# A two-layer kernel on eight cores: loads, weights, tables and wave chain of the front rebuilt, and the interleaved work placed anew

## Chip, cores and metric

The kernel runs on all 8 cores of one Trainium2 chip, each core on its own share of the output, with no exchange between them. The metric is device time in microseconds of the slowest core.

## The reference, cut to what matters

`x` is (32 samples, 64 channels, 1024 positions). Two layers follow each other, each a "condition" (a mix along one axis) and a quantized product along the positions, added to its input:

```python
# layer 0
h  = einsum('bct,bcd->bdt', x, weights[condition])       # 64 x 64 matrix chosen by the sample
w0 = (six_bit_codes(qweight) - zero_point) * scale       # (1024, 1024), 3 words hold 4 codes
x  = x + einsum('bsk,nk->bsn', h, w0) + bias
# layer 1
u  = x * (arange(1024) < length[:, None])                # per-sample mask
K  = 2 * Re( einsum('hn,hnl->hl', Cs, exp(dtA * arange(1024))) )   # one kernel per channel
y  = (causal convolution of u with K) + u * D;  y = y * mask
w_l = take_along_axis(lut4, low 4 bits of the code);  w_h = take_along_axis(lut8, all 8 bits)
x  = x + where(norm(y) > 64, y @ w_h.T, y @ w_l.T) + bias
```

The codes of layer 1 come as bit planes (plane p holds bit p of 32 weights per word).

## The kernel before, in words

A core has 16 of the 64 channels (512 rows: channel, sample) and 512 of the 1024 output positions of layer 1. Its work has four stages, and one job that is cut into 44 units and laid between them:

- **Mix.** `mix(j)` (L788), j = 0 to 3, multiplies one quad of four blocks of `x` (2 MB, four loads of 512 KB: `xin` for even j, a part of `w1` for odd j) by the block-diagonal `wbd`. ScalarE copies the result out (`rows_of_h`, L664), TensorE transposes it (`turn`, L798), ScalarE writes its high part (`high_of_h`, L676) and VectorE its low part (`low_of_h`, L1121). `wbd` is made by an indirect load of the chosen rows (GpSimd, L355), a store to DRAM (`w_dram`, L288) and a strided load back (L294).
- **Layer 0's product.** 16 tiles (`TILES`; L843, a tile is 16 matmuls of 128 columns by 256). Its weights are `q_t`: VectorE takes the codes out of the words (`unpack`, L1019: four operations of 512 elements for each of four pieces), ScalarE turns them into fp32r (`convert`, L593). Each tile is scaled and added to `x1t` on VectorE (L1143), after ScalarE (`zero_points`, L689) and GpSimd (`add`, L487) have added the zero points and the bias; GpSimd then masks it into `x1m` (L510). Two PSUM banks alternate, so tile n waits for the addition of tile n-2.
- **Convolution.** Four groups of four channels (L878). The kernels' wave chain (`par`, `waves`, `e_long`, `e_short`; GpSimd L404 to L481, VectorE L1034, ScalarE `exps` and `wave`) gives 16 kernels of 1024 values through one small product (`make_kernels`, L779); they go to `kpad` in DRAM, and SyncE loads each back as a Toeplitz block (`strips`, `spare`; L335), 128 shifted rows, each in 8 pieces of 512 bytes.
- **Layer 1's product.** `w_hi`, `w_lo` and `xc` (L911), 8 products of 24 matmuls, then the choice and the output (L1187, L1191).
- **The units: layer 1's weights by a table product.** 128 groups of 4 output positions in 11 chunks (the first of 8 groups, the others of 12). For each chunk VectorE makes the matches of the low 5 bits (`matches`, L948) and a one-hot matrix (`spread`, L968, eight operations), and GpSimd a block-diagonal table (`block_diag`, L364: three operations for each chunk, from `lutc`, the table in three bf16 parts). A unit (`unit`, L756; 4 for each chunk) is 72 matmuls of 128 by 36 columns (L768; 48 in the first chunk), three selections on VectorE (L1002), and two copies on ScalarE (`store`, L618). Two pairs of PSUM banks alternate, so unit v waits for the copies of unit v-2.

The low bit words of chunks from 1 on are made once: VectorE forms all 16 combinations of four planes (`four_bits`, L931), they are stored to DRAM (`four_dram`, L582) and loaded back for each chunk (`load_lo`, L540).

The order of the work is written out by hand, the same for all engines, by the table `AFTER` (L241): how many units follow each stage. Before, it is

```python
AFTER = {"start": 2, "mix0": 2, "mix1": 3, "turned": 2}
AFTER |= {f"ffn{n}": 1 for n in range(NT)}
AFTER |= {f"conv{q}{h}": 1 if h == "a" else (1, 2, 1, 3)[q] for q in range(GROUPS) for h in "ab"}
```

so 9 units stand ahead of the first tile, 16 among the tiles, 11 in the convolution and 8 in layer 1's product. SyncE's queue issues over thirty small and large loads one after the other (L259 to L310): ten small ones, then the `w_dram` store, quad 0, `wbd`, the first piece of raw codes (`raw`), eight more small constants (L298), quad 1 and the other pieces. ScalarE's queue issues the bit words.

## Time and profile before

| | us |
|---|---|
| median of 3 runs (280.59 to 282.95) | 280.94 |
| the profiled execution's own time | 279.06 |
| its span, slowest core (core 2 of 8) | 277.3 |
| spans of the 8 cores | 267.2 to 277.3 |
| TensorE busy (79% of the span) | 219.1 |
| VectorE busy (55%) | 153.5 |
| GpSimd busy (38%) | 106.0 |
| ScalarE busy (27%) | 75.0 |

The span runs from a core's first to its last instruction; the execution's own time is 1.8 us longer. Busy times overlap between engines. TensorE's weight loads are counted apart (PEld). A name such as `ps<-bd,onehot` gives what is written and what is read, and L768 is a line of the kernel. "Idle before" is the time in which the engine had nothing to run ahead of the instruction, with what ended it. "issue" is time in which it waited for nothing that the profile shows.

### The profile page before, as it was taken

The page shows a single profiled execution, that of the slowest core. Times are in us where ns is not written, and L with a number is a line of the kernel's source. Part 1 is how long each engine was busy: PE and PEld are TensorE (multiplying, and loading weights), DVE is VectorE, ACT ScalarE, POOL GpSimd, SP SyncE. Part 2 cuts the span into 40 slices and gives each one's busy share as a digit, 9 for nine tenths or more (in the row PEclk, how much of TensorE's full clock was granted, in tenths as well). Part 3 has the DMA queues.
Part 4 walks back from the last instruction along what each step waited for, and adds up shares of the span by engine and source line. Part 5 has one row for each costly group of instructions (what it writes and reads, how often), then busy time and mean ns, then how long its engine had stood idle before and what let it go on. Part 6 is the DMA issues. An engine that isn't in the chain of part 4 may idle for free.

```text
span 277.3 us, 9198 instructions; the slowest of 8 cores (267.2 to 277.3 us)
## 1 busy us (share of the span) xinstructions
PE 219.1 (79%) x4074; PEld 176.5 (64%) x4074; DVE 153.5 (55%) x343; ACT 75.0 (27%) x185; POOL 106.0 (38%) x127
## 2 busy tenths in 40 slices
PE   0040550767598979999999999499998999999994
PEld 0040050366578879999995657336478788888884
DVE  4860667763837435868588664444359585223102
ACT  2304056186634241131311061300532401013000
POOL 2426161965393218284646009000306950002400
PEclk9999995757599979999999999969999999999999
DMA  6899769499630194552624942940100001001011
GB/s 151 228 214 251 180 177 340 184 321 251 229 74 1 37 278 133 110 156 73 156 80 73 276 117 40 236 111 2 51 32 5 22 5 38 5 0 40 0 40 38
DMA packets 34087, 32.95 MB, mean 119 GB/s; under 512 B 6064, under 2 KB 31040, under 8 KB 33792
## 3 DMA queue, kind: packets, MB, share of 16 engines
q1 hardware_dynamic: 27184, 24.76, 31.9%
q10 hardware_dynamic: 6816, 7.47, 11.1%
q8 instruction: 32, 0.52, 0.8%
q0 software_dynamic: 48, 0.13, 0.1%
q14 instruction: 7, 0.06, 0.1%
HBM read 30.06 MB, written 2.30 MB: 117 GB/s over the span
## 4 chain that ended last, share of the span: by engine, by line
PE 60%; DVE 10%; issue 9%; DMA 9%; POOL 4%; POOLq 4%; ACT 1%; ACTq 1%; DVEq 1%; SPq 1%
PE ps L768 17%; PE ps L911 15%; PE ps L878 13%; PE ps L843 10%; DMA four_dram<-fours 3%; DMA lo_words<-four_dram 3%; DVE y_sb L1166 3%; DMA bitsel<-in_bitsel 2%; DVE ps L1002 2%; DVE onehot L984 1%; PE ps L794 1%; POOLq L418 1%; PE ps L887 1%; PE ps L812 1%; POOL bd L371 1%
## 5 line engine op out<-in xcount | busy, mean ns | idle before, releaser
L768 PE MATMUL ps<-bd,onehot 128*128 128x36 bf16 x3072 | 85.7, 180 | 30.2 <-DVE onehot L986 16.9
L768 PEld LDWEIGHTS ps<-bd,onehot 128*128 128x128 fp8e4 x3072 | 82.3, 97 | 39.4 <-issue 33.0
L1002 DVE COPY_PREDICATED ps<-hi_words,ps 128x384 f32<-128x384 uint8 (+1 forms) x132 | 51.2, 388 | 36.2 <-PE ps L768 29.3
L627 ACT ACTIVATE w<-ps 128x96 f32<-128x96 f32 (+1 forms) x88 | 16.8, 245 | 125.2 <-DVE ps L1002 124.1
L911 PE MATMUL ps<-xc,w_hi 128*128 128x512 f32 (+1 forms) x144 | 42.9, 373 | 0.0
L371 POOL TENSOR_TENSOR bd<-lutc,own_bf 128x432 bf16<-128x432 bf16 (+1 forms) x33 | 29.8, 931 | 25.9 <-PE ps L768 22.9
L843 PE MATMUL ps<-ht,q_t 128*128 128x256 f32 x256 | 36.7, 299 | 0.0
L520 POOL TENSOR_TENSOR w_lo<-w,w_hi 128x1024 fp32r<-128x1024 f32 x8 | 19.1, 2421 | 44.0 <-ACT w_hi L649 44.0
L878 PE MATMUL ps<-strips,x1m 128*32 128x512 f32 (+3 forms) x336 | 34.7, 506 | 0.2 <-POOL x1m L510 0.2
L843 PEld LDWEIGHTS ps<-ht,q_t 128*128 128x128 f32 x256 | 33.8, 203 | 0.0
L911 PEld LDWEIGHTS ps<-xc,w_hi 128*128 128x128 f32 x144 | 26.1, 189 | 4.4 <-issue 0.2
L911 PE MATMUL ps<-xc,w_lo 128*128 128x512 f32 (+1 forms) x72 | 26.3, 366 | 0.0
L492 POOL TENSOR_TENSOR x1t<-x1t,added 128x256 f32<-128x256 f32 x16 | 12.1, 760 | 27.6 <-ACT added L694 27.6
L984 DVE TENSOR_SCALAR onehot<-lo_words 128x768 uint16<-128x768 uint16 x70 | 22.1, 386 | 0.8
L878 PEld LDWEIGHTS ps<-strips,x1m 128*32 128x32 f32 x336 | 12.1, 113 | 14.5 <-issue 13.1
L1166 DVE TENSOR_TENSOR y_sb<-ps,mask_row 128x1024 f32<-128x1024 f32 x4 | 7.6, 1900 | 18.7 <-PE ps L878 18.7
L510 POOL TENSOR_TENSOR x1m<-x1t,mask_in 128x256 f32<-128x256 f32 x16 | 12.4, 777 | 9.1 <-DVE x1t L1143 9.1
L1143 DVE SCALAR_TENSOR_TENSOR x1t<-ps,chan,x1t 128x256 f32<-128x256 f32 x16 | 11.0, 688 | 7.4 <-PE ps L843 5.5
L911 PEld LDWEIGHTS ps<-xc,w_lo 128*128 128x128 f32 x72 | 13.6, 189 | 2.1 <-issue 0.2
L1187 DVE COPY_PREDICATED ps<-mask,ps 128x512 f32<-128x512 int32 (+1 forms) x5 | 2.9, 590 | 21.0 <-PE ps L911 21.0
L794 PE MATMUL ps<-xin,wbd 128*32 128x512 f32 x32 | 5.6, 829 | 11.1 <-DMA wbd<-w_dram 11.1
L957 DVE SCALAR_TENSOR_TENSOR lo_words<-lo_words,code_mask 128x384 int32<-128x384 int32 x10 | 8.7, 869 | 7.9 <-DMA lo_words<-four_dram 7.9
(129 smaller groups left out, 202.1 us busy)
## 6 DMA issues: line engine op xcount, KB each, us to landing
strips<-kpad SPq DMA_DIRECT2D x14, 512.0 KB, 6.0
xin<-in_x SPq DMA_DIRECT2D x8, 512.0 KB, 11.0
w<-in_x SPq DMA_DIRECT2D x8, 512.0 KB, 11.1
raw<-in_q SPq DMA_DIRECT2D x4, 768.0 KB, 10.6
x1t<-in_xt SPq DMA_DIRECT2D x2, 1024.0 KB, 7.1
lo_words<-in_lo_top ACTq DMA_DIRECT2D x10, 192.0 KB, 6.5
lo_words<-four_dram ACTq DMA_DIRECT2D x10, 192.0 KB, 8.3
hi_words<-in_hi ACTq DMA_DIRECT2D x10, 144.0 KB, 6.7
```

What stands on the lines that cost most here:

```text
L371: last = g.tensor_tensor(bd[c % 2][:, part, 0:n, :].rearrange("p k (a l) -> p k a l", a=GO), lutc[:, part, g0:g0 + n, :].unsqueeze(2).to_b ...
L492: g.tensor_tensor(rows_of(n), rows_of(n), added[n % 2][:], ALU.add).then_inc(xb_ok, 1)
L510: g.tensor_tensor(x1m[:, :, k, h * HB:(h + 1) * HB], rows_of(n), mask_in[:, k, h * HB:(h + 1) * HB].unsqueeze(1).to_broadcast([P, D, HB]), ...
L520: g.tensor_tensor(w_lo[:, l, :, s], w1[:, l, :, s], hi.bitcast(F32), ALU.subtract).then_inc(wlo_ok, 1)
L627: last = a.activation(w1[:, l, t:t + 2, s], view[:, :, :, leaf], ACT.Copy)
L768: last = mm(ps[:, 4 + 2 * u + i, k * GO * LW:(k + 1) * GO * LW], onehot[c % 2][:, k, t + i, :], bd[c % 2][:, part, k, :], start=(part == 0 ...
L843: last = mm(ps[:, 2 + n % 2, 0:HR], q_t[:, t, k * P:(k + 1) * P], ht[part][:, t, h * HR:(h + 1) * HR], start=(t == 0 and part == 0), stop= ...
L878: last = mm(banks(0)[32 * i:32 * i + 32, a:b], x1m[:, TOGETHER * q + i, j, :], blocks, start=(j == 0), stop=(b == (j + 1) * P))
L911: last = mm(y, weights, x[:, t, rows], start=(t == 0 and n == 0), stop=(t == KT - 1 and n == 2))
L984: last = ts(o, src, 6 - b, 0x4040, ALU.logical_shift_left, ALU.bitwise_and)
L1002: last = v.copy_predicated(view[:, :, :, 0:w], masks[:, l].unsqueeze(3).to_broadcast([P, 2, k, w]), view[:, :, :, w:2 * w])
L1166: tt(y_sb[:].rearrange("p (k s q) -> p k q s", s=8, q=16), banks(0).rearrange("p (k q s) -> p k q s", s=8, q=16), mask_row[:].rearrange("p ...
```

## The change

1. **Loads.** The small constants are packed by the host into two arrays, `small_all` (704 bytes a partition) and `const_all`, so SyncE issues two loads for eighteen. The first piece of the table (`lut_rest`) goes to ScalarE's queue, and is now 20 groups, not 8.
2. **`wbd`.** The gather, the store and the load back go. `wtab` (16 sets by 1024) is loaded whole, VectorE makes a one-hot matrix of the samples' sets (`chosen`), 32 small matmuls choose, two ScalarE copies place the result.
3. **Tables on ScalarE.** `block_diag` moves from GpSimd (3 operations of 432) to ScalarE (4 copies of 3 x 12 x 9 elements with a per-partition scale); the table's rests move to VectorE.
4. **The wave chain** moves from GpSimd to VectorE in pieces between the tiles; only the 16-column arithmetic (`weights_of_waves`) stays on GpSimd. The kernels are made at tile 12 (before: ahead of tile 2). GpSimd's masks (`x1m`) go to VectorE too.
5. **Raw codes** are loaded into `q_t`'s own place and unpacked there as 16-bit halves by two operations of 1024 and 3072; `convert` is one ScalarE operation of 2048 for each piece. Tiles 0 to 3 need only pieces 0 and 2.
6. **Bit words.** Chunks 0, 1 and 2 take all five planes directly (`lo_direct`, 640 + 960 + 960 KB) and five operations of VectorE for each; `four_bits` and its store come at tile 2. `hi_words` has three buffers.
7. **Columns.** `q_t`, `strips` and `w_hi` are laid out by tile, so each partition's row of a Toeplitz block is one run of 4 KB (before: 8 runs of 512 bytes), and at most three of the first eight loads are out at a time.
8. **Order.** Tiles go half by half, the mixes 2 and 3 follow tiles 3 and 7 (before: 0 and 2). `x1t`'s first half is loaded ahead of the raw pieces 1 and 3. 8 units stand ahead of the first tile, 18 among the tiles, 11 in the convolution (some between its blocks) and 7 in layer 1's product.

The core of the diff:

```diff
-TILES = [(h, k) for h in range(2) for k in range(KT // 2)] + [(h, k) for k in range(KT // 2, KT) for h in range(2)]
+TILES = [(h, k) for h in range(2) for k in range(KT)]
-MIX_AFTER, TURN_AFTER = {0: 2, 2: 3}, {1: 2, 3: 3}
+MIX_AFTER = {3: 2, 7: 3}
+TURN_AFTER = {5: 2, 7: 3}
+UNITS_UP_TO_TILES = (2, 4, 1, 1, 0)
+UNITS_AFTER_TILE = (0, 0, 1, 0, 2, 1, 0, 1, 0, 2, 0, 2, 1, 5, 1, 2)
+UNITS_IN_CONV = ((1, 0, 2, 0), (1, 0, 1, 1), (0, 0, 2, 0), (0, 0, 1, 2))
+MASKS_BEHIND = (0, 0, 0, 0, 0, 0, 0, 6, 1, 0, 0, 0, 1, 2, 0, 3)
+KERNELS_AT = 12
...
 # SyncE
+            sp.dma_start(small_all[:], ins["small_all"]).then_inc(ld_small, 16)
+            sp.dma_start(wtab[:], ins["wtab"]).then_inc(ld_wtab, 16)
             load_quad(0)
+            sp.dma_start(lut_rest[:, LUT_PIECES[1]], ins["lut"][:, LUT_PIECES[1]]).then_inc(ld_lut1, 16)
+            sp.dma_start(const_all[:], ins["const_all"]).then_inc(ld_const, 16)
             load_raw(0)
+            load_quad(1)
+            load_raw(2)
+            load_xt(0)
+            load_xt(1)
             load_raw(1)
+            load_raw(3)
             load_quad(2)
+            load_xt(2)
             load_quad(3)
...
+                if X_OUT <= d < 8:
+                    sp.wait_ge(ld_t[d - X_OUT], 16)
-                src = bass.AP(tensor=kpad.tensor, offset=d * (P + T) + 1, ap=[[1, P], [P, KT], [1, P]])
+                src = bass.AP(tensor=kpad.tensor, offset=d * (P + T) + 1, ap=[[1, P], [1, T]])
...
 # ScalarE
+            def block_diag(c):
+                for o in range(GO):
+                    last = a.activation(bd[c % 2][:, :, 0:n, o * LW:(o + 1) * LW], lutc[:, :, g0:g0 + n, :], ACT.Copy,
+                                        scale=own_block[:, o:o + 1])
...
 # TensorE
+            for b2 in range(2):
+                for d in range(D):
+                    last = mm(ps[b2 * C:(b2 + 1) * C, 0, d * PAIRS:(d + 1) * PAIRS], wtab[:, d * C:(d + 1) * C],
+                              chosen[:].rearrange("s (j two) -> s two j", two=2)[:, b2], start=True, stop=True)
...
 # VectorE, ahead of the tiles
+            rest_of_lut(0, 1)
+            rest_of_lut(0, 2)
+            matches(0, range(LOW))
+            spread(0)
+            angles_of_waves()
+            matches(1, range(0, 3))
+            unit(0)
+            unit(1)
+            matches(1, range(3, LOW))
+            unit(2)
+            spread(1)
+            rest_of_lut(1, 1)
+            masks_and_zero_points()
+            unit(3)
+            unpack(0)
+            unit(4)
+            rest_of_lut(1, 2)
+            unit(5)
             low_of_h(0)
+            unpack(1)
+            unit(6)
+            matches(2, range(LOW))
+            unit(7)
+            low_of_h(1)
+            spread(2)
...
+                halves = q_raw[:, 4 * half:4 * half + 4, 4 * gi:4 * gi + 4, :].bitcast(U16)
+                ts(halves[:, :, 3], halves[:, :, 0], 6, 63, ALU.logical_shift_right, ALU.bitwise_and)
+                ts(halves[:, :, 0:3], halves[:, :, 0:3], 63, None, ALU.bitwise_and).then_inc(code_un, 1)
```

## Rows read from the trace of the kernel before

**Rows 1.** spans, first to last instruction, and mean granted TensorE clock, by core

```profile
core 2: 277.3 us, clock 0.932
```

**Rows 2.** chain that ended last, front: start us, length us, what

```profile
10.38 9.06 DMA four_dram<-fours
...
20.14 8.78 DMA lo_words<-four_dram
...
67.81 4.44 issue
```

**Rows 3.** engines and DMA by stretch, core 2 (columns in the first line)

```profile
core 2: us, PE busy (x) PEld busy (x) DVE busy (x) ACT busy (x) POOL busy (x), PEclk, DMA share, GB/s
20.00:40.00 20.00, 7.53 (x120) 4.25 (x120) 9.18 (x36) 4.92 (x11) 10.04 (x8) 1.00 0.80 203
40.00:64.50 24.50, 12.25 (x240) 8.71 (x240) 17.39 (x41) 12.98 (x32) 14.22 (x32) 0.62 0.87 275
101.00:148.00 47.00, 47.00 (x1057) 46.37 (x1056) 32.50 (x76) 11.30 (x37) 26.68 (x34) 0.97 0.49 124
```

**Rows 4.** TensorE in order of time: start us, us, what [idle before it]

```profile
31.06 3.64 PE L794 MATMUL ps<-xin,wbd 128*32 128x512 f32 x16 [11.15 <-DMA wbd<-w_dram]
...
48.30 3.64 PE L794 MATMUL ps<-w,wbd 128*32 128x512 f32 x16 [8.64 <-DMA w<-in_x]
...
74.40 3.08 PE L843 MATMUL ps<-ht,q_t 128*128 128x256 f32 x16
77.41 1.92 PE L794 MATMUL ps<-xin,wbd 128*32 128x512 f32 x16
...
111.74 1.97 PE L768 MATMUL ps<-bd,onehot 128*128 128x36 bf16 x72
113.56 2.15 PE L843 MATMUL ps<-ht,q_t 128*128 128x256 f32 x16
...
148.18 7.95 PE L878 MATMUL ps<-strips,x1m 128*32 128x512 f32 x96 [0.18 <-POOL x1m L510]
```

**Rows 5.** chain that ended last, the convolution

```profile
175.59 3.95 issue
...
179.78 10.92 PE ps L878 x96
...
195.56 7.92 PE ps L878 x96
```

**Rows 6.** VectorE in order of time, front: start us, us, what

```profile
28.94 0.62 DVE L957 SCALAR_TENSOR_TENSOR lo_words<-lo_words,code_mask 128x384 int32<-128x384 int32 x1 [7.89 <-DMA lo_words<-four_dram]
29.48 0.17 DVE L1060 TENSOR_SCALAR lexp<-lpar 128x32 f32<-128x32 f32 x1
...
33.76 0.17 DVE L1083 TENSOR_SCALAR par<-par 128x16 f32<-128x16 f32 x1
...
36.90 0.18 DVE L1096 TENSOR_TENSOR par<-par,par 128x16 f32<-128x16 f32 x1
...
41.45 0.43 DVE L1025 TENSOR_SCALAR codes<-raw 128x512 int32<-128x512 int32 x1 [2.31 <-DMA raw<-in_q]
...
44.24 1.97 DVE L984 TENSOR_SCALAR onehot<-lo_words 128x768 uint16<-128x768 uint16 x7
...
57.51 1.33 DVE L1002 COPY_PREDICATED ps<-hi_words,ps 128x384 f32<-128x384 uint8 x3
```

**Rows 7.** groups of instructions: count | busy us, mean ns of one | idle before

```profile
L694 ACT ACTIVATE added<-hsum_bc,chan,nzs 128x256 f32<-128x256 f32 x16 | 9.4, 599 | 3.5 <-issue 3.3
...
L1125 DVE TENSOR_TENSOR ht<-ps,ht 128x1024 fp32r<-128x1024 f32 x4 | 4.9, 1223 | 5.8 <-ACT ht L679 5.8
...
L984 DVE TENSOR_SCALAR onehot<-lo_first 128x512 uint16<-128x512 uint16 x7 | 3.8, 615 | 0.1
```

**Rows 8.** DMA queue (packets, MB, share), and an issue (KB each, us to landing)

```profile
q8 instruction: 32, 0.52, 0.8%
...
strips<-kpad SPq DMA_DIRECT2D x14, 512.0 KB, 6.0
```

More of the change, by code:

```diff
@@ L717, in _ @@
             zero_points(1)
-            wave()
-            store_all("turned")
+            act.wait_ge(leaves, 4)
+            block_diag(2)
             for n in range(NT):
@@ L1015, in units, with spread_due @@
-            def units(stage):
+                    if late and c in LATE:
+                        due[0] = c + 1
+                    else:
+                        spread(c + 1)
+            due = [0]
+            def spread_due():
+                if due[0]:
+                    spread(due[0])
+                    due[0] = 0
+            def units(stage, late=False):
                 for vi in spans.get(stage, ()):
-                    unit(vi)
+                    if UNITS[vi][1] == 0:
+                        spread_due()
+                    unit(vi, late)
```

794 lines of the change are left out of this document (407 added, 387 removed).

## The prediction

> **What bounds the kernel now.** I read the spans first, then the busy shares by stretch, then TensorE in order of time, and last the chain of waits. The slowest core needs 277.3 us [rows 1]; the execution's own time is 279.06, which is 1.9 us under the median of 280.94, so I sum against 279.06 and add 1.9 at the end.
>
> The kernel has two regimes. From 101 to 148 us TensorE is busy for all of 47.00 us while VectorE has 32.50 and ScalarE 11.30 [rows 3]: there TensorE is the bound, and a pair of one tile and one unit comes every 3.8 us (unit at 111.74, next tile at 113.56 [rows 4], so a unit is 1.82 and a tile 2.0). Up to 64.5 us TensorE does little: 7.53 us of 20 and 12.25 of 24.5 [rows 3]. The first tile starts at 74.40 [rows 4]. What it waits for is loads: 11.15 us for `wbd`, which went through DRAM, and 8.64 us for quad 1 [rows 4]; the chain has 9.06 us for storing the bit combinations and 8.78 us for loading them back [rows 2]. So a time saved ahead of 74.4 moves everything behind it, whereas VectorE work moved into the tiles is free only while it fits beside TensorE.
>
> **The front, until the first tile.** What the change removes: the gather, store and strided load of `wbd`; the `four_dram` round trip ahead of chunk 1; the wait of all tiles for all four pieces of codes. Two things can then be last.
>
> *VectorE.* Its sequence is now long, and I add it up. `small_all` should land at about 4.9 us (an estimate; it must lie between the start and the store at 10.38, by when all the small ones were in [rows 2]). Arithmetic up to `freq`: 29.48 to 33.93, 4.5 us [rows 6]. Then the first table's rests 1.6, five matches of 256 at about 0.45, 2.3 (the 384 wide one took 0.62 [rows 6]), and the spread: eight operations of at most 0.28 (1.97 for 7 [rows 6]) and 0.4 for the high words, 2.2 at the narrower width. One-hot 0 is ready at 15.5, about where it is now. From there to the end of `low_of_h(1)`: angles 3.1 (33.93 to 37.08 [rows 6]), matches of chunks 1 and 2, 10 x 0.62 = 6.2, units 0 to 3 at 1.1 and 4 to 7 at 1.33 [rows 6] = 9.7 with the first ones narrower, spread 1 2.7, two table rests 2.4 (972 elements, priced by 1.22 for 1024 [rows 7]), masks 0.8, two unpackings 2.8 (four operations of 0.34 apart now, the first shown as 0.43 [rows 6]; two longer ones of the same bytes then), two low parts 2.5 [rows 7]. Sum 30.2, so 45.7 us. Part 0 of the tile can start 1 us sooner, and I allow 1.3 us for waits in the sequence: **the first tile at 46.0**.
>
> *The loads.* Ahead of `mix(1)` come 5.6 MB on SyncE's queue and 2.2 MB on ScalarE's, 7.8 MB together. At the rates seen of 203 and 275 GB/s [rows 3] that ends at 41 or 31 us (2.5 for the first packet). `mix(1)` is wanted by 38: 3.64 us at the low clock [rows 4], copy 1.2, transposes 1.2, high part 1.0, low part 1.2. So at 230 GB/s both meet, and at 203 the loads are last by 3 to 5 us. I take VectorE as last, because the slow stretch contains the small runs of the DRAM trips, which go.
>
> The other moves are hidden there. The 32 choosing matmuls run from about 5 us, beside VectorE's arithmetic; bounds 2 and 8 us, taken 4. The tables on ScalarE: four copies of 324 elements. A scaled copy of 256 took 0.60 [rows 7]; between 0.47 and 0.75 each, taken 0.65, so 2.6 us for a chunk. Two of them end at 15 to 16 us, with the one-hot. ScalarE's own front sum (about 20 us behind 21) ends with VectorE's. Moving 28.4 us: 74.4 to 46.0. If that cover goes, each us of ScalarE there costs one.
>
> **A price that hangs on a port.** On the first chunk one spread operation of 512 elements took 0.615 us [rows 7], where later ones of 768 took 0.28 [rows 6]; the slow ones ran while GpSimd made its tables. The change leaves GpSimd almost nothing there, so I price by 0.28.
> The Trainium skill, SBUF — State Buffer, "Who interferes with whom", says that GpSimd and a VectorE operation in a two-port mode take one port pair by an exclusive lock. By that rule, the trace agrees: 0.615 beside GpSimd against 0.28.
>
> **Among the tiles.** Now 73.8 us (74.40 to 148.18 [rows 4]). After, for TensorE: 16 tiles x 2.0 = 32.0; 18 units x 1.82 = 32.8; two mixes 3.8 (1.92 [rows 4]); two times eight transposes 2.0; kernels 1.1; two sums 1.3. That is 73.0. For VectorE: 16 additions at 0.7 = 11.2; 18 units 23.9; four spreads 10.8; four matches 2.5; two unpackings 2.8; two low parts 2.5; the bit combinations 4.3; the wave chain 8.5 (four operations of 512 at 0.3 to 0.6, three roundings of two each, one damping, five products); 16 masks at 0.31 (by 1.22 for 1024 [rows 7]) to 0.75, taken 0.42 = 6.7. That is 73.2. ScalarE has some 45, the tables among it, and does not bind.
>
> So VectorE rises from 69% to about as much work as TensorE, and neither covers the other fully: every unit waits for a selection two units back. From this I take 2.5 us of stalls (bounds 0 and 12). Tile 2 waits for sums, zero points, `add` and addition that now start only behind tile 0: 0.6 + 1.3 + 0.8 + 0.7 + passing on, less tile 1, 2 us. In all 77.5 us, 3.7 more than now, for two more units and one more sum; the convolution starts at 123.5 instead of 148.2.
>
> GpSimd's work there is 16 additions. SyncE's queue: quads 2 and 3 are wanted at about 55 and 72 and come by 50 and 60. The kernels come only at tile 12, with nine units and four tiles behind, 24 us; four blocks of 512 KB at 6.0 us each, overlapping [rows 8], fit.
>
> **Convolution.** TensorE stands still for 3.95 us with nothing to wait for, and the group after it takes 10.92 instead of 7.92 [rows 5], a lower clock. Both fall while the blocks for the last groups are loaded in 512-byte runs. With 4 KB runs I expect most of the stall and the slow group to go: bounds 0 and 6.95, taken 6.0. The same 11 units stand here, so nothing else is added; half-selection and row mask run beside the first group.
> The profile's instruction queue moved 0.52 MB in 32 packets, 16 KB each [rows 8]. The Trainium skill, Runtime: NRT & Kernel Launch, "Instruction fetch mechanics", describes code refilled in 16 KiB blocks, mostly hidden. By it these stalls would be no cost of code, and could stay after the change; the row of 4.44 us [rows 2] speaks for the opposite.
>
> **Last stage.** One unit fewer, 1.8 us. The 4 KB layout of `w_hi` I price at nothing; TensorE's moving side is unchanged in width (bounds -0.5 and +0.5).
>
> **Sum.** -28.4 + 3.7 - 6.0 - 1.8 = -32.5, from 279.06 to 246.6, with 1.9 for the median 248.5. Other cores may end later than core 2 did, but the stalls in which they differ shrink; I allow -1.5 for that: **247 us**.
>
> **Rivals.**
> - *Everything hides.* First tile at 44, no stalls among the tiles, conv gain of 6.95: 2 + 4.5 + 1 us less, 239. For it: TensorE ran 47.00 of 47.00 [rows 3] in such a stretch. Against: VectorE had a third free there. 0.20.
> - *Bytes bind the front.* At 203 GB/s [rows 3] and with codes and x behind each other the first tile comes at 54: 255. For it: DMA share 0.80 and 0.87 [rows 3]. Against: the DRAM trips are gone. 0.14.
> - *VectorE binds the tiles.* Waits in both directions, 12 us rather than 2.5 and some in the convolution: 258. For it: 73.2 against 73.0. 0.14.
> - *Code refills still stall.* The 4.44 and 3.95 us [rows 2, 5] come back in other places, the front being full of transfers: +8, 255. 0.06.
> - *Slower than before.* VectorE is slowed everywhere it now works, as it was at 0.615 for 512, over twice the 0.28 for 768 [rows 6, 7]; GpSimd's additions and small operations still run there, and the work that moved to VectorE is exposed. At 1.5 times its prices the 73.2 us among the tiles become 110, 32 more than my 77.5, and the front's 30.2 become 45, 15 more: 294. It decides from a factor of 1.36 on (100 us among the tiles, +22, and +11 in the front: 280). Against: GpSimd has 12 us of additions in 77. 0.03.
> - *It doesn't do what it says*: the front's waits go, but others of the same length (ScalarE's queue, blocked by seven early loads, holds up the tables) take their place: 279. 0.02.
>
> **How the numbers follow.** The forecast (242 to 252) has 0.41. The range 236 to 261 holds it and the four cases around it. About what a measurement of this kernel tells from no change is 1%; faster by over 1%: all but the last two, 0.95; within 1% 0.02; slower 0.03.
>
> **What would show it.** Right: first tile of layer 0 at 43 to 49 us, `mix(0)` before 26; the one-hot at 15 to 17; GpSimd busy under 50 us, ScalarE above 95, VectorE 150 to 165; spread operations at 0.28; no gap above 2 us in the convolution and no group of 10.9. Wrong: a first tile behind 52 (loads), TensorE idle over 6 us among the tiles (VectorE), or VectorE's operations as long as before.

## The result, and the profile after

The changed kernel takes 262.24 us (median of 6 runs, 260.27 to 267.39) against 281.48 (6 runs, 280.19 to 282.97) of the kernel before: ratio 0.930, 95% interval 0.923 to 0.937. The forecast was 247.0, range 236 to 261. The gain is 19 us and not 34. A second measurement of the same kernel gave 0.925 (0.918 to 0.932), half a per cent away, so differences of that size between kernels say nothing here.

The first thing to read is again the span of each core. Core 7 is the slowest, with core 3 close behind it; before, core 0 (277.0 us) was as close to core 2 [rows 1]:

```profile
core 3: 259.1 us, clock 0.960
...
core 7: 259.9 us, clock 0.934
```

So I cut every core's TensorE timeline at the same three instructions (first tile, first matmul of the convolution, first of the last product) and took the median of the 8 cores, for both kernels and later for every experiment. "Stalls" is TensorE's idle time that ends in "issue", "waits" the idle time that another engine or a load ends, both within the tile stage, gaps of over 0.15 us counted. (The recorded expectations give 3.7 us of waits for `a3`; counted in this way they are 4.5.) The last stage ends with the last matmul:

| us, median of 8 cores | first tile at | tile stage | stalls | waits | convolution | last stage |
|---|---|---|---|---|---|---|
| before | 74.1 | 73.1 | 1.8 | 1.0 | 60.3 | 60.8 |
| forecast | 46.0 | 77.5 | | 4.5 | 58.7 (from core 2) | 59.0 |
| after | 46.6 | 90.5 | 4.9 | 7.3 | 57.2 | 58.4 |
| after, measured again | 47.0 | 89.9 | 4.9 | 7.6 | 57.4 | 58.4 |

Three stages came out at the length that was forecast. The miss is the tile stage: 13.0 us in the median of the cores, 16.7 on core 7, the slowest. Over the cores it runs from 84.0 to 94.2. (The stages of three experiments below, `d2`, `e2` and `b4`, come from profiles of disturbed runs with one die slower, and on the other die alone the tile stage is up to 1.4 us shorter; their ratios don't.)

TensorE in order of time, core 7, beside [rows 4]:

```profile
4.26 6.57 PE L756 MATMUL ps<-chosen,wtab 16*64 16x16 f32 x64 [4.26 <-DMA wtab<-in_wtab]
13.79 3.04 PE L743 MATMUL ps<-bd,onehot 128*128 128x36 bf16 x96 [2.97 <-DVE onehot L980]
20.00 3.64 PE L776 MATMUL ps<-xin,wbd 128*32 128x512 f32 x16 [3.17 <-DMA xin<-in_x]
...
47.59 1.19 PE L830 MATMUL ps<-ht,q_t 128*128 128x256 f32 x8 [1.60 <-issue]
...
80.89 1.23 PE L787 MATMUL ps<-const_all,h_sb 128*128 128x128 f32 x8 [1.51 <-ACT hsum_seen L623]
...
102.57 1.13 PE L766 MATMUL ps<-e_short,e_long 128*128 128x128 f32 x8 [1.70 <-DVE e_long L1074]
...
115.06 4.31 PE L743 MATMUL ps<-bd,onehot 128*128 128x36 bf16 x129 [0.52 <-ACT w L579]
...
122.94 2.77 PE L743 MATMUL ps<-bd,onehot 128*128 128x36 bf16 x87 [3.57 <-issue]
125.55 3.25 PE L830 MATMUL ps<-ht,q_t 128*128 128x256 f32 x16
128.64 0.79 PE L743 MATMUL ps<-bd,onehot 128*128 128x36 bf16 x25
132.98 1.57 PE L743 MATMUL ps<-bd,onehot 128*128 128x36 bf16 x47 [3.54 <-issue]
134.38 3.76 PE L830 MATMUL ps<-ht,q_t 128*128 128x256 f32 x16
```

Read the first four rows against the prediction's list: one-hot at 13.7, `mix(0)` at 20.0, first tile at 47.6. (The choosing matmuls take 6.57 us where 4 were taken, but `mix(0)` waits for its load and not for them.) Then the small waits: 1.51 for ScalarE's sums, 1.70 for VectorE's product. And then two rows of another kind: 3.57 us after 129 of two units' 144 matmuls and 3.54 us after 25 of a unit's 72. The matmuls on both sides of the gap have the same inputs and wait for nothing. The tile behind each takes 3.25 and 3.76 us, where one takes 2.15 [rows 4].

By stretch, core 7 (columns in the first line), beside [rows 3]:

```profile
core 7: us, PE busy (x) PEld busy (x) DVE busy (x) ACT busy (x) POOL busy (x), PEclk, DMA share, GB/s
20.00:47.60 27.60, 21.18 (x433) 14.79 (x433) 19.03 (x44) 14.71 (x29) 8.36 (x27) 0.81 1.01 309
...
65.00:85.00 20.00, 17.41 (x370) 15.60 (x369) 18.58 (x41) 9.54 (x23) 3.76 (x5) 1.00 0.42 107
85.00:105.00 20.00, 18.11 (x377) 17.98 (x378) 18.81 (x40) 10.36 (x20) 5.41 (x6) 1.00 0.16 43
105.00:122.00 17.00, 12.40 (x367) 11.95 (x366) 11.29 (x30) 7.99 (x26) 1.60 (x2) 0.78 0.50 87
122.00:141.70 19.70, 15.21 (x335) 14.99 (x334) 10.01 (x27) 3.37 (x12) 0.00 (x0) 0.67 0.94 209
```

The same view for the whole tile stage of this core:

```profile
47.59:141.73 94.14, 79.19 (x1616) 74.54 (x1616) 73.04 (x163) 42.27 (x97) 14.49 (x18) 0.87 0.56 140
```

VectorE is busy for 73.0 us of the stage (73.3 in the median of the cores), and the forecast had 73.2: its work was counted rightly. What was wrong is how long two engines take that have as much work as each other. The stage has two parts. From 65 to 105 us VectorE is busy for 37.4 of 40 us, while TensorE runs at full clock and there is little traffic: VectorE is the bound, and TensorE has 35.5. From 105 on VectorE has time, the transfers rise to a share of 0.94, and TensorE is idle for 9.1 of 36.7 us, with a granted clock of 0.78 and then 0.67. In the front VectorE has 19.03 of 27.60 us and the queues 1.01 (fully loaded): what I had called the second candidate there was as near as the first.

The convolution in the chain, where [rows 5] had the 3.95 and the 10.92; the largest group is now 8.04 and no gap stands there:

```profile
171.19 8.04 PE ps L865 x90
```

VectorE in order of time, front and the end of the wave chain, beside [rows 6]:

```profile
11.94 1.50 DVE L978 TENSOR_SCALAR onehot<-lo_direct 128x512 uint16<-128x512 uint16 x7
13.37 0.28 DVE L980 TENSOR_SCALAR onehot<-lo_direct 128x512 uint16<-128x512 uint16 x1
...
98.51 1.23 DVE L1069 TENSOR_TENSOR waves<-waves,par 128x512 f32<-128x512 f32 x1
99.67 1.22 DVE L1070 TENSOR_TENSOR e_short<-waves,e_short 128x512 f32<-128x512 f32 x1
```

Eight spread operations of 512 elements take 1.7 us in all where GpSimd has nothing to do. The durations of single spread operations (ns, shortest, median, longest), core 7 here and core 2 before, and the GpSimd operation beside the longest one of before:

```profile
L978 DVE TENSOR_SCALAR onehot<-lo_words x56: 348/352/2389, 79.2 to 211.3; 128x768 uint16<-128x768 uint16 x56
...
L984 DVE TENSOR_SCALAR onehot<-lo_first x7: 279/280/2310, 12.7 to 16.2; 128x512 uint16<-128x512 uint16 x7
...
13.23 2.34 POOL L397 TENSOR_TENSOR lut_rest<-lut_rest,lutc 128x1080 f32<-128x1080 f32 x1
```

So the mean of 0.615 us [rows 7] is that of one operation of 2.31 us, which started beside a GpSimd operation of 2.34 us and ended with it, of one of 0.60, and of five of 0.28. Among the tiles of the changed kernel a spread takes what it took before; on core 7:

```profile
93.94 1.97 DVE L978 TENSOR_SCALAR onehot<-lo_words 128x768 uint16<-128x768 uint16 x7
```

A group of instructions, beside [rows 7]:

```profile
L1191 DVE TENSOR_TENSOR x1m<-x1t,mask_in 128x256 f32<-128x256 f32 x16 | 7.5, 511 | 0.7
```

The table copies take 0.59 (taken 0.65), a mask 0.51, or 0.47 of busy time (taken 0.42). And the page's block loads, beside [rows 8] (KB each, us to landing):

```profile
strips<-kpad SPq DMA_DIRECT2D x14, 512.0 KB, 7.7
```

They take longer than before, 7.7 instead of 6.0 us. The first eight are issued as fast as three in flight allow, from 115.3 to 138.2 us on core 7; before, on core 2, the same eight were issued from 104.3 to 146.2 us, one about every 6 us.

### The profile page after: what moved, and what is told of

The parts are those of the page before. It is cut to its first block, busy times and chain, and to the rows that moved or that the text cites. A ratio compares the mean times of both kernels' runs of the same rounds, so it can differ in the third digit from the quotient of the medians.

```text
span 259.9 us, 9339 instructions; the slowest of 8 cores (251.7 to 259.9 us)
## 1 busy us (share of the span) xinstructions
PE 224.7 (86%) x4138; PEld 185.3 (71%) x4138; DVE 166.4 (64%) x380; ACT 95.2 (37%) x219; POOL 45.3 (17%) x63
## 2 busy tenths in 40 slices
DMA packets 19016, 33.83 MB, mean 130 GB/s; under 512 B 1920, under 2 KB 14480, under 8 KB 18848
## 4 chain that ended last, share of the span: by engine, by line
PE 56%; DVE 18%; DMA 11%; DVEq 7%; issue 5%; SPq 1%; ACT 1%; POOL 0%; ACTq 0%; POOLq 0%
PE ps L743 18%; PE ps L900 17%; PE ps L865 12%; DMA xin<-in_x 6%; PE ps L830 5%; DVE ps L996 5%; DMA lo_direct<-in_lo 4%; DVE onehot L978 3%; DVEq L995 2%; PE ps L876 2%; DVE x1t L1223 1%; DVE y_sb L1261 1%; PE ps L776 1%; DVE lo_direct L960 1%; DVE front L938 1%
## 5 line engine op out<-in xcount | busy, mean ns | idle before, releaser
L830 PE MATMUL ps<-ht,q_t 128*128 128x256 f32 x256 | 38.0, 308 | 3.0 <-issue 1.6
L830 PEld LDWEIGHTS ps<-ht,q_t 128*128 128x128 f32 x256 | 35.3, 212 | 4.4 <-ACT q_t L546 1.8
L865 PE MATMUL ps<-strips,x1m 128*32 128x512 f32 (+3 forms) x336 | 32.4, 487 | 0.0
L447 POOL TENSOR_TENSOR w_lo<-w,w_hi 128x1024 fp32r<-128x1024 f32 x8 | 19.2, 2431 | 72.9 <-ACT w_hi L605 72.9
L512 ACT ACTIVATE bd<-lutc,small_all 128x324 bf16<-128x324 bf16 (+1 forms) x44 | 21.7, 586 | 0.1
L865 PEld LDWEIGHTS ps<-strips,x1m 128*32 128x32 f32 x336 | 11.7, 110 | 13.7 <-issue 12.2
L389 POOL TENSOR_TENSOR x1t<-x1t,added 128x256 f32<-128x256 f32 x16 | 12.9, 818 | 48.9 <-ACT added L645 48.9
L978 DVE TENSOR_SCALAR onehot<-lo_words 128x768 uint16<-128x768 uint16 x56 | 18.3, 399 | 0.6
L1223 DVE SCALAR_TENSOR_TENSOR x1t<-ps,const_all,x1t 128x256 f32<-128x256 f32 x16 | 10.8, 680 | 5.0 <-POOL x1t L389 2.6
L756 PE MATMUL ps<-chosen,wtab 16*64 16x16 f32 x64 | 6.6, 263 | 4.3 <-DMA wtab<-in_wtab 4.3
L756 PEld LDWEIGHTS ps<-chosen,wtab 16*64 16x64 f32 x64 | 6.5, 221 | 4.2 <-DVE chosen L1078 4.2
L645 ACT ACTIVATE added<-hsum_bc,const_all,nzs 128x256 f32<-128x256 f32 x16 | 9.0, 592 | 1.1 <-POOL x1t L389 0.9
```

What stands on the lines that cost most here:

```text
L389: g.tensor_tensor(rows_of(n), rows_of(n), added[n % 2][:], ALU.add).then_inc(xb_ok, 1)
L447: g.tensor_tensor(w_lo[:, l, :, s], w1[:, l, :, s], hi.bitcast(F32), ALU.subtract).then_inc(wlo_ok, 1)
L512: last = a.activation(bd[c % 2][:, :, 0:n, o * LW:(o + 1) * LW], lutc[:, :, g0:g0 + n, :], ACT.Copy, scale=own_block[:, o:o + 1])
L756: last = mm(ps[b2 * C:(b2 + 1) * C, 0, d * PAIRS:(d + 1) * PAIRS], wtab[:, d * C:(d + 1) * C], chosen[:].rearrange("s (j two) -> s two j", ...
L830: last = mm(ps[:, 2 + n % 2, 0:HR], q_t[:, k, t, :], ht[part][:, t, h * HR:(h + 1) * HR], start=(t == 0 and part == 0), stop=(t == KT - 1 ...
L865: last = mm(banks(0)[32 * i:32 * i + 32, a:b], x1m[:, TOGETHER * q + i, j, :], blocks, start=(j == 0), stop=(b == (j + 1) * P))
```

## The experiments

All ratios are to the kernel before, from runs on the same chip, with the 95% interval. "Stage" is the tile stage, with its stalls and waits, as in the table above.

**Where do the 13 us lie: VectorE, or the burst of block loads?** The two causes were first taken away one at a time.

`a3_less_vector`:

```diff
+                    if l == 1 and late:
+                        continue
...
-                    if place == ROUNDED[i]:
-                        fraction_of_wave(i)
```

> Leaves out, among the tiles, the middle one of the three selections of each unit (18 x 0.45 us with its drain) and the six rounding operations of the wave chain (3.7 us): about 11.5 us of VectorE's work, no work of TensorE. Theory C (VectorE sets the tile stage): 8 to 11 us shorter there, whole 0.895 to 0.905 of the kernel before. If code refills and load bursts alone made the stage longer than forecast: under 2 us, 0.925 or more.

Measured 257.16 us, 0.915 (0.906 to 0.923). Stage 84.7, stalls 3.7, waits 4.5; convolution 57.6. VectorE's busy time in the stage falls by 10.5 us (73.3 to 62.8), and 5.8 us of it come back as time: more than the 2 us at most that were expected if VectorE were no cause, and less than the 8 to 11 if it were the only one. (The sine's scale on ScalarE is changed with it.) Core 0 of this kernel by stretch, with the columns of the earlier table:

```profile
65.00:85.00 20.00, 17.71 (x374) 15.97 (x371) 14.58 (x32) 9.52 (x23) 3.34 (x5) 1.00 0.39 107
85.00:105.00 20.00, 19.16 (x421) 18.96 (x421) 17.76 (x39) 12.34 (x24) 5.15 (x6) 1.00 0.21 50
```

Here TensorE has 36.9 of the 40 us, where the same core had 35.13 in the changed kernel; VectorE fell from 37.13 to 32.34.

`a1_paced_blocks` (one block load in flight, and the second four only behind the last tile):

```diff
-X_OUT = 3
+X_OUT = 1
...
+                if d == 4:
+                    sp.wait_ge(x1_ok, NT)
```

> The changed kernel with one Toeplitz block in flight at a time (before three) and blocks 4 to 7 held until the last tile is added. Theory A (the burst of Toeplitz loads holds up TensorE's code refills): the 3 to 7 us of stalls without a visible cause at the end of the tiles shrink to under 1.5 us, and the low clock behind them goes; the tile stage, 84 to 94 us by core, becomes 80 to 87, the whole 3 to 7 us faster than the changed kernel (0.905 to 0.92 of the kernel before), if the convolution's second group does not wait for its blocks. Theory B (the stalls come from TensorE's own density of instructions, whatever the loads do): stalls and time as they are, 0.93. Theory C (VectorE alone sets the tile stage): as B.

Measured 268.09 us (262.96 to 274.49) beside 283.06; its four runs lie too far apart for a ratio. Stage 88.4, stalls 0.5, waits 12.0; convolution 60.2. Core 5, TensorE in order of time:

```profile
127.00 1.33 PE L745 MATMUL ps<-bd,onehot 128*128 128x36 bf16 x47 [0.36 <-issue]
...
137.33 5.77 PE L867 MATMUL ps<-strips,x1m 128*32 128x512 f32 x32 [3.38 <-DMA strips<-kpad]
```

The stall after 25 of 72 matmuls is down to 0.36 us, at the same place in the program. In its stead TensorE waits 3.38 us for the fourth block. Of 4.4 us of stalls taken away the stage keeps 2.1.

`b2_burst_added` (eight transfers of 512 KB from DRAM to DRAM behind the row mask's load, ahead of the kernels' store, which waits for them on this queue):

```diff
+            for i in range(8):
+                sp.dma_start(scratch[i], ins["x"][i]).then_inc(ld_extra, 16)
+            sp.wait_ge(ld_extra, 128)
             sp.wait_ge(k_ev, 1)
```

> The changed kernel with eight more transfers of 512 KB, from device memory to device memory, issued at about 83 us, where TensorE now has no stall and few transfers run. They touch no tile and nothing waits for them but SyncE's own queue. Theory A: TensorE shows stalls of 1 to 5 us without a visible cause between 85 and 105 us, inside units and tiles and not at their starts, on most cores, and the time rises by 1 to 5 us. Theory B (the stalls do not come from transfers): none there, time as it is, 0.93.

Measured 283.32 us, 1.016 (1.000 to 1.032): the whole gain of the change gone, where 1 to 5 us were expected. Stage 108.3, stalls 8.9, waits 19.2. Core 2, in order of time:

```profile
101.88 0.64 PE L748 MATMUL ps<-bd,onehot 128*128 128x36 bf16 x19
108.86 1.77 PE L748 MATMUL ps<-bd,onehot 128*128 128x36 bf16 x53 [6.34 <-issue]
118.84 2.32 PE L748 MATMUL ps<-bd,onehot 128*128 128x36 bf16 x72 [8.20 <-ACT w L584]
```

and by stretch, with the columns of the earlier table (PEclk, DMA share and GB/s are the last three):

```profile
85.00:105.00 20.00, 16.25 (x307) 15.97 (x305) 9.88 (x20) 9.82 (x15) 3.49 (x5) 0.91 0.92 160
```

A burst with which TensorE has nothing to do puts a gap of 6.34 us into a unit that had none, and gaps of 3.2 to 6.9 us stand at the same place, after 19 of 72 matmuls, on all eight cores. That is the smaller part of the loss, 4.0 us of stalls in the stage. The larger is that the burst delays the bit words: on this core VectorE waits 15.96 us for `lo_words`, and with it TensorE (8.20).

**What is the stall?** Its places speak. In the changed kernel the gap after 25 of 72 matmuls (between 122 and 133 us) stands on 7 of 8 cores, in its second measurement on all 8, 0.77 to 6.43 us long; other gaps come after 129 of 144 and 65 of 144. With one load in flight four of eight cores still have it, 0.36 to 1.22 us long in `a1` and 0.96 to 2.32 in `d1` below. So the place is fixed by the program, and the length is not. From the end of one gap of core 7 to the end of the next, with the columns of the earlier table:

```profile
122.93:132.97 10.04, 6.49 (x128) 6.37 (x128) 6.64 (x19) 0.78 (x4) 0.00 (x0) 0.67 0.99 207
```

That is 128 matmuls and 128 weight loads, 256 instructions. The same holds in all twenty traces: behind 20 us there are 490 gaps of over 0.3 us with no visible cause in a row of matmuls of one line, whose places in TensorE's order differ by whole multiples of 256 instructions, give or take one. The 3.95 us of [rows 5] is one of them. Only seven gaps in such rows stand elsewhere, all at one place of the kernel before, and the 4.44 us of [rows 2] is one of these (below). The traffic of two stretches of core 7 that end with such a gap, and of one stretch without, by queue:

```profile
q1 hardware_dynamic: 190, 0.67, 84.5%
q8 instruction: 1, 0.02, 1.6%
...
q1 hardware_dynamic: 280, 1.04, 66.5%
q8 instruction: 1, 0.02, 1.4%
...
q10 hardware_dynamic: 272, 0.34, 60.7%
q1 hardware_dynamic: 158, 0.56, 41.1%
```

(119.4 to 122.9, 129 to 133, 122.9 to 129 us.) The stretch without a gap is as full of data as the others; what it lacks is a packet of the instruction queue. That queue moves 16 KB a packet [rows 8], and in each of the 490 cases the last such packet landed 0.6 to 1.7 us ahead of TensorE's restart (median 1.4), though from 110 to 150 us these packets come only every 5.9 us. So in these gaps TensorE waits for the next block of its own code. What stays argued is why the block is late: that it stands in line with the data. For it speak `b2`, and the shorter gaps with one load in flight. One gap doesn't fit: core 6 of the kernel before has 2.04 us at 125.3 us, at a place of this kind, with a DMA share of 0.00 in the gap and 0.09 just ahead of it. No run here took the code fetch away by itself.
The Trainium skill, Runtime: NRT & Kernel Launch, "Instruction fetch mechanics", says that crossing a 16 KiB block of code costs little and is mostly hidden. By it, no gap would stand there; the trace agrees for a quiet stretch (no such gap between 49 and 114 us on core 7) and disagrees where the DMA share is above 0.9 (3.57 and 3.54 us on core 7, 6.16 on core 1).

**Do the two causes add up?** Two first tries moved the wave chain and the kernels two tiles ahead, so that paced blocks are not late.

`b1_early_paced` and, with `a3`'s omissions as well, `c2_both_less`:

```diff
-WEIGHTED = (10, 0)
-WAVE_AFTER = 9
-KERNELS_AT = 12
-COPIED_AT = 11
-SKIP_ADDED_AT = 12
+WEIGHTED = (8, 0)
+WAVE_AFTER = 7
+KERNELS_AT = 10
+COPIED_AT = 9
+SKIP_ADDED_AT = 10
...
-X_OUT = 3
+X_OUT = 1
```

> The changed kernel with the kernels of the convolution made at tile 10 (not 12) and one Toeplitz block in flight at a time. Theory A (a burst of block loads holds up TensorE's code refills; paced alone, the blocks then came too late): stalls without a visible cause in the tile stage under 1.5 us (4.9 in the median now), no wait for blocks at the convolution, tile stage 83 to 87 us and 0.905 to 0.92 of the kernel before. If VectorE alone sets the stage, the chain comes earlier but nothing is gained: 0.925 to 0.935.

> Leaves out the middle selection of the units among the tiles and the six rounding operations (as a3), and has the kernels at tile 10 and one block in flight (as b1). If VectorE's work and the refill stalls are two separate parts of what the forecast missed in the tile stage, both go: 77 to 81 us there, against 90.5 and a forecast of 77.5, and the whole 9 to 12 us under the anchor. If they are one (stalls only fill time in which VectorE is behind anyway): 83 to 85, as with a3 alone, 5 to 6 us under the anchor.

Measured 265.41, 0.948 (0.931 to 0.966), stage 89.1, stalls 2.1, waits 9.6; and 266.08, 0.936 (0.924 to 0.947), stage 88.3, stalls 2.4, waits 9.0. Taking both away was worse than taking one: the stage that I expected of `c2`, 77 to 81 us, was missed by more than 7. Two things had been changed at once, so they were set apart: `d1_paced_alone` is only `X_OUT = 1`, `d2_less_paced` is that with `a3`'s omissions, `d3_less_early` is `a3`'s omissions with only the early chain.

> Only the pacing: a block load waits for the one before it rather than for the one three before, so that one 512 KB load is in flight instead of three; no wait for the last tile, nothing moved. Theory (TensorE's stalls inside a unit come from a fetch of code that waits behind the blocks' packets, and are worth what they last and the slow clock behind them): stalls inside units under 1.5 us instead of 4.9, the tile stage 85 to 87 instead of 90.5, the convolution no longer than 58, 257 to 259 us. Rival (the stalls only take the place of waits for VectorE): the tile stage 89 to 91 and 261 to 264 us, as with the two paced versions before, in which something else was moved as well.

> The version that leaves out the roundings of the waves' phases and the first selection of the late units (so some 11.5 us of VectorE's work), and one load in flight on top. Without the pacing its tile stage was 84.7 us with 3.7 us of stalls inside units and 3.7 of waits for others. Theory (the two causes add where nothing else is moved): stalls under 1.5, waits under 4, the tile stage 80 to 82, 252 to 254 us. Rival (they don't add): 84 to 86 and 257 us or more.

> The version that leaves out the same VectorE work, and the waves' chain, the kernels' product and so the blocks two tiles earlier, three loads in flight as in the changed kernel. It differs from the version with both removals only by the pacing. If the earlier chain is what ate the gain there (2.15 us of waiting for ScalarE's waves and 1.85 for the long product): the tile stage 87 to 90 and 261 to 266 us. If the earlier chain is harmless: 84 to 85 and 257 us, as without it.

| kernel | ratio (interval) | stage | stalls | waits | convolution | both stages |
|---|---|---|---|---|---|---|
| after | 0.930 (0.923 to 0.937) | 90.5 | 4.9 | 7.3 | 57.2 | 147.7 |
| `d1`: paced | 0.937 (0.930 to 0.944) | 87.5 | 2.0 | 10.4 | 62.3 | 149.8 |
| `a3`: less VectorE | 0.915 (0.906 to 0.923) | 84.7 | 3.7 | 4.5 | 57.6 | 142.3 |
| `d2`: less VectorE, paced | 0.929 (0.921 to 0.936) | 85.4 | 1.3 | 7.8 | 60.5 | 145.9 |
| `d3`: less VectorE, early chain | 0.937 (0.929 to 0.945) | 91.4 | 4.8 | 7.9 | 56.6 | 148.0 |

The theory for `d1` failed: the stage gave 3.0 us as it said, but the convolution took 5.1 back. The chain of `d1`, core 0, shows where:

```profile
121.84 6.90 DMA strips<-kpad
128.81 3.68 DMA strips<-kpad
...
149.03 6.14 DMA strips<-kpad
155.31 3.43 PE ps L865 x32
```

One load at a time takes 3.6 to 6.9 us, eight of them 39 us, and the second group of the convolution starts only when the eighth has landed, at 155.3 us. Of `d2` the rival came true: with both causes taken away its stage (85.4) is no shorter than that of `a3` (84.7), for 2.4 us fewer of stalls bring 3.3 us more of waits, those for blocks among them. So no run shows that the two causes add up; pacing brings a wait of its own, and hides what it saves. And the early chain costs 5.7 us over both stages (148.0 against 142.3), not nothing. Core 0 of `d3`:

```profile
94.44 2.23 PE L743 MATMUL ps<-bd,onehot 128*128 128x36 bf16 x72 [2.15 <-ACT w L579]
98.61 2.04 PE L766 MATMUL ps<-e_short,e_long 128*128 128x128 f32 x8 [1.95 <-DVE e_long L1076]
...
122.52 2.65 PE L743 MATMUL ps<-bd,onehot 128*128 128x36 bf16 x83 [4.39 <-issue]
```

Pulled forward, the chain falls where VectorE and ScalarE have no slack, and TensorE waits for both.

`e2_two_in_flight` is `X_OUT = 2` alone.

> Two block loads in flight instead of three, else the changed kernel. With one in flight the tile stage took 87.5 us (3 less) and the convolution 62.3 (5 more), since the second four blocks landed only when the convolution wanted them. If the stalls fall with what is in flight and two still keep the blocks ahead of the convolution: tile stage 88 to 89, convolution 57 to 58, 259 to 262 us. If the same bytes stall TensorE just as long, only later: 147 to 149 us together, 261 to 264 us.

Measured 264.98 us, 0.924 (0.917 to 0.931). Stage 85.3 with 2.3 of stalls, convolution 62.2 with 3.6 of stalls, together 147.5 against 147.7. So stalls do not vanish with two loads in flight; they follow the loads into the convolution, as the last expectation had it.

**Can VectorE's work go elsewhere?** With all work kept: `a2_masks_gpsimd` puts the masks on GpSimd from tile 4 on; `c4_products_gpsimd` also the damping and the five products; `d4_masks_paced` is `a2` with `X_OUT = 1`; `b4_tables_gpsimd` undoes the move of the tables to ScalarE.

```diff
+                if n >= 4:
+                    masks_to(min(n, masks_made[0] + 2))
...
-                masks(MASKS_AHEAD[n])
```

> The changed kernel with its 16 masks back on GpSimd. Theory C (VectorE sets the tile stage): VectorE has 16 operations of 0.4 to 0.5 us less, the tile stage falls by 4 to 7 us and the time to about 0.91 of the kernel before. Rival (the port): GpSimd's 16 masks make VectorE's operations beside them longer, from 0.28 towards 0.6 for a spread operation, and the gain is under 1 us, 0.925 to 0.94.

> The changed kernel with the masks, the damping product and the five products of the wave chain on GpSimd: 12 us less on VectorE among the tiles, GpSimd from 45 to some 66 us busy. Theory (VectorE binds the stage, and what waits for GpSimd is not on the path): the stage falls by 4 to 7 us and the time by as much under the anchor. Rival (port, and additions queued behind the products): within 1 us of the anchor or above it.

> All work kept: the masks on GpSimd from tile 4 on, and one block load in flight instead of three. If the two causes add: the tile stage 84 to 86 (88.1 with the masks moved alone, less 3 of stalls), 256 to 258 us, better than the changed kernel by 1.5 to 2%. If they don't, or if the masks, late on GpSimd, hold the first group of the convolution: 260 to 264 us.

> The changed kernel with the block-diagonal tables back on GpSimd (three operations of 432 for a chunk), the rest as it is. The forecast's price: VectorE's spread operations beside them go from 0.28 towards 0.4 to 0.6 us, VectorE's busy time rises by 5 to 12 us and, as it binds the tile stage, the whole by 4 to 9 us (0.945 to 0.965). If the port costs nothing here, ScalarE's relief shows: same or 1 to 2 us faster, 0.92 to 0.93.

| | us | ratio (interval) | stage | stalls | waits | convolution |
|---|---|---|---|---|---|---|
| `a2` | 261.36 | 0.928 (0.914 to 0.943) | 88.1 | 4.5 | 6.7 | 57.5 |
| `c4` | 265.72 | 0.940 (0.933 to 0.947) | 93.0 | 4.2 | 9.4 | 59.1 |
| `d4` | 263.47 | 0.934 (0.926 to 0.941) | 87.5 | 0.5 | 10.9 | 60.7 |
| `b4` | 272.44 | 0.950 (0.939 to 0.962) | 93.1 | 5.4 | 10.7 | 58.1 |

The masks alone give 2.4 us in the stage (4 to 7 expected) and nothing that the total can tell. The products make it worse: the waits rise by 2.1 us. Tables back on GpSimd cost 2.1 to 2.6% of the time before, with the two measurements of the changed kernel; VectorE's busy time rises by 7.8 us (174.2 against 166.4), as expected, though the median of a single spread operation stays at 0.35 us. None beats the changed kernel.

**The front and the order within it.** `b3_matches_behind` moves the matches of chunk 2 behind `low_of_h(1)`; `c3_quad_held` lets SyncE wait for the first mix's transposes before it loads quad 2.

```diff
-            matches(2, range(LOW))
-            dve.drain()
             unit(7)
             low_of_h(1)
+            matches(2, range(LOW))
+            dve.drain()
```

```diff
+            sp.wait_ge(ht_mm, 2)
             load_quad(2)
```

> The changed kernel with chunk 2's five matches on VectorE behind the low part of the last transposes, not ahead of them. If the front waits for that chunk's 960 KB of bit words (2.5 us on the slowest core): the first tile at 42 to 44 us, not 46.6, and up to 2 us gained in all, as VectorE has the same work later. If VectorE's own sum sets it: 43 to 44 too, but the tile stage is longer by the same 3 us and the whole is the same, 0.93. If mix 1 and its loads set it: still 46 to 47.

> The changed kernel with quad 2's 2 MB not issued until the second transposes are done (before: at about 32 us, wanted at 61). If bytes set the front after all: codes, bit words of chunk 2 and the second piece of x1t come earlier, first tile at 43 to 45 us, not 46.6, and 1 to 2 us less in all. If VectorE's sum sets it: 46 to 47. Risk: quad 2 is late for its mix behind tile 3, 1 to 3 us more in the tile stage.

`b3`: 265.28 us, 0.952 (0.942 to 0.962), first tile 45.8, stage 91.8, convolution 59.2. `c3`: 263.11, 0.929 (0.919 to 0.940), first tile 47.2, stage 90.9. The first tile moves by about a microsecond at most: neither VectorE's matches nor quad 2 alone is what comes last. What `b3` saves ahead of the tile it pays with more behind it, and it is slower than the changed kernel by over 2% of the time before.

**Do the 4 KB columns matter?** `a4_columns_512` asked for each block in 8 pieces of 512 bytes, put end to end in the same place.

```diff
-ap=[[1, P], [1, T]]
+ap=[[1, P], [P, KT], [1, P]]
```

> The changed kernel with each row of a Toeplitz block in 8 runs of 512 bytes as before, all else the same. If the long runs bring what the forecast gave them in the convolution: the stall without a visible cause of 1.3 to 4 us and a slow group come back, there or at the end of the tiles, time 0.94 to 0.955 of the kernel before. If run length does not matter to the refills: 0.93, same.

Measured 260.85, 0.927 (0.916 to 0.938), as the changed kernel. But it says nothing: its page counts 19016 packets, exactly as many as the changed kernel's; so the pieces had been put together again, and the transfers were the same. `e1_runs_of_512` interleaves two blocks in SBUF, so the pieces cannot be joined (a block then also waits for its neighbour's tile):

```diff
-        return spare[d % 2][:] if e is None else strips[:, e]
+        pair = spares if e is None else strips[:, e - e % 2:e - e % 2 + 2]
+        pair = pair.rearrange("p e k m -> p (e k m)").rearrange("p (k e m) -> p e k m", e=2, m=P)
+        return pair[:, (d if e is None else e) % 2]
```

> Blocks of the convolution interleaved in pairs in SBUF, so that a load writes eight separate runs of 512 bytes in each partition; the earlier trial of this had asked for eight runs that lay end to end, and its trace counts the same 19016 packets as the changed kernel, so it had changed nothing. Here the packets must rise by 14,000 or more, else this is void too. If the long runs matter (what the forecast held for the convolution): a strips load takes 8 us or more, the stalls within units grow above the 4.9 us of the changed kernel, tile stage and convolution together 150 us or more instead of 147.7, 265 us and more. If the length of the runs is not what counts, only the bytes in flight: 146.5 to 149 us together, within 1% of the changed kernel, 260 to 264 us.

Measured 271.77 us beside 285.84, 0.941 (0.932 to 0.950). Its page:

```profile
DMA packets 33352, 33.83 MB, mean 126 GB/s; under 512 B 1920, under 2 KB 30864, under 8 KB 33184
...
strips<-kpad SPq DMA_DIRECT2D x14, 512.0 KB, 9.8
```

14336 packets more, as eight for one must give (16 loads of 128 rows, 7 more each), and 9.8 us to landing instead of 7.7. Core 2, in order of time:

```profile
155.13 0.45 PE L745 MATMUL ps<-bd,onehot 128*128 128x36 bf16 x9 [2.54 <-issue]
181.72 1.07 PE L867 MATMUL ps<-strips,x1m 128*32 128x512 f32 x2 [2.99 <-issue]
```

The stalls are back in the convolution, as they were before the change [rows 5]: 3.6 us of them instead of 0.5, convolution 63.3 instead of 57.2; tile stage 88.3. Together 151.6 against 147.7: the long runs are worth some 4 us, though half of the loads also start a tile later here, which no run sets apart. The intervals of the two ratios overlap; the landing times and the stalls of the convolution are what tells the kernels apart.

`c1_after_again` is the changed kernel itself.

> The changed kernel itself, beside the others of this set on the same chip: the anchor for small differences. 0.925 to 0.95 of the kernel before; tile stage 88 to 92 us in the median of the cores, 3 to 6 us of it stalls without a visible cause.

Measured 261.78, 0.925 (0.918 to 0.932); its stages stand in the first table.

## Why the prediction was wrong, step by step

- **The front: right in size.** 46.6 against 46.0 at the first tile, `mix(0)` at 20.0, the one-hot at 13.7 (forecast 15 to 17), GpSimd 45.3 us busy, ScalarE 95.2, VectorE 166.4 (forecast up to 165). Not right was "I take VectorE as last": VectorE had 19.03 of 27.60 us there, the queues a share of 1.01, TensorE waited for both in turn, and neither `b3` nor `c3` moved the first tile by more than about a microsecond.
- **The tile stage: the step that failed.** "In all 77.5 us" had 73.0 of TensorE's own work and 4.5 of stalls and waits. Measured are 90.5: 7.3 of waits (2.8 more than allowed), 4.9 of stalls inside units, which the sum did not have in this stage at all, and 78.3 of work (90.5 less 4.9 less 7.3), 5.3 more than counted. Core 7 shows what that last part is: granted clock 0.78 and 0.67 over the last 37 us, tiles of 3.25 and 3.76 us behind the gaps.
  - "From this I take 2.5 us of stalls (bounds 0 and 12)" named the right mechanism: VectorE binds, as the 37.4 busy of 40 us show, and with 10.5 us less for it the stage is 5.8 shorter (`a3`). VectorE's work itself was sized rightly (73.3 measured, 73.2 counted); what was undersized is the cost of the coupling between the two engines. The warning was there: [rows 3] has VectorE at 32.50 of 47.00, a third free, and the forecast filled it to 73.2 of 77.5.
  - "four blocks of 512 KB at 6.0 us each, overlapping [rows 8], fit": they do fit, and eight of them came close upon each other, three in flight at a time. I asked only whether the blocks come in time, and not what their burst does to an engine that fetches its own code meanwhile. `b2` shows the kind of price: a burst of as many bytes at another place costs the same kind of gap there, 4.0 us of stalls in all.
- **"The row of 4.44 us [rows 2] speaks for the opposite": a misreading.** The row says "issue", and I took it as a stall without a cause. VectorE of the kernel before, core 2, has the cause:

```profile
69.46 0.37 DVE L975 TENSOR_SCALAR hi_words<-hi_words,bitsel 128x288 int32<-128x288 int32 x1 [4.19 <-DMA hi_words<-in_hi]
...
71.79 0.35 DVE L986 TENSOR_SCALAR onehot<-lo_words 128x768 uint16<-128x768 uint16 x1
```

  The one-hot was done at 72.14 and the unit started 4.44 behind 67.81, at 72.25: it had waited for a load, through VectorE. Its place, too, is not a multiple of 256 instructions away from the others. Only the 3.95 us of [rows 5] was a stall of the other kind. A gap between two units can be a wait that the records hide; one inside a unit, among matmuls that wait for nothing, can't.
- **"A price that hangs on a port": right in the end, by a misread row.** The 0.615 us was read as what such an operation costs beside GpSimd. It is a mean: one operation of 2.31 us waited for GpSimd's to end, one took 0.60, and the other five 0.28. The 0.28 for 768 elements is 1.97 us divided by seven, a rate, and it holds among the tiles of the changed kernel (1.97 for seven again).
- **The convolution: right in level, half of it by luck.** 57.2 where 58.7 followed from core 2 less 6.0. But core 2 had the longest convolution of all cores before, 64.7 us; the median had 60.3, so in the median the gain is 3.1 and not 6.0. "With 4 KB runs I expect most of the stall and the slow group to go" is borne out by `e1` in kind: with pieces of 512 bytes the convolution takes 6.1 us more. Not foreseen was that the tile stage is 2.2 us shorter then, so that 3.9 us remain over both stages.
- **The last stage: right**, 2.4 us instead of 1.8 less.
- **The rivals.** "Code refills still stall" (+8, chance 0.06) and "VectorE binds the tiles" (12 us of stalls, 258, 0.14) both came, each in part: 4.9 of stalls and 7.3 of waits. I had given each its own case and none to both. Each case alone lies inside the range; the two forecast prices together (11 and 8 us on top of 247) leave it. That both are at work is shown by `a3` and by the gaps; that their prices add is not.

What stays open: how the 5.3 us of slower work divide between the clock after a gap and other causes; why the code block is late in each case; and what limits the front, where no single change moved the first tile.

## What to carry to other kernels

When an order is filled up until two engines have the same amount of work, the stage is longer than either: here 73.0 and 73.2 us of content became 90.5, part of it by stalls of code. Where small causes don't exclude each other, give a case to several of them together. Read a mean only beside its shortest and longest, and a gap in a timeline by its place in the program: what comes back at whole blocks of instructions is code. Ask of every burst of loads not only whether it comes in time but who else is fetching then; pacing is no free cure, for a load alone in flight brings fewer bytes for each microsecond and the consumer then waits. And count the packets of an experiment before reading its time.

## What the runs showed of the hardware

- TensorE stops in the middle of a row of matmuls with nothing to wait for, at places that are whole multiples of 256 of its instructions apart (490 gaps of over 0.3 us in twenty traces), and starts again 0.6 to 1.7 us behind the landing of a 16 KB packet of the instruction queue. With three block loads in flight the gap after 25 of 72 matmuls was 0.8 to 6.4 us long, with one in flight 0.4 to 2.3 us, on four of eight cores.
- A 512 KB load from DRAM in runs of 512 bytes lands in 9.8 us (`e1`), in runs of 4 KB in 7.7, with three of the first eight in flight; with one in flight (`d1`) in 3.6 to 6.9 us.
- A VectorE operation can wait for a GpSimd operation beside it to end: 2.31 us where its like take 0.28, beside GpSimd's 2.34. In the wave chain, products of two inputs of 512 fp32 elements take 0.69 us alone and 1.22 or 1.23 beside GpSimd's additions (98.5 to 100.9 us on core 7); in `d3`, where the additions fall later, the product that was slow takes 0.69.
